# Four one-bank slots for ScalarE's ring and three for VectorE's in a gated cross-attention and mixture-of-experts block

## The chip, the cores and the metric

The kernel runs on one core of one Trainium2 chip. The metric is device time in microseconds (us) of one execution, the median of the runs shown. Engine names: TensorE (PE in the rows; its weight loads are PEld), VectorE (DVE), ScalarE (ACT), GpSimd (POOL), SyncE (SP, which issues most DMAs). PSUM, the memory that matmuls write, has eight banks here, each of 128 partitions x 512 float32.

## The reference

A block of a Flamingo-like model for 16 batches: 256 tokens x of width 128 attend to 1601 context rows of width 128, 16 heads of depth 8, and then go through a mixture of 8 experts (two chosen per token) with a shared expert. Cut to what matters:

```python
qh = split(layernorm(x) @ wq.T + wq_b); kh = split(ctx @ wk.T + wk_b); vh = split(ctx @ wv.T + wv_b)
logits = einsum('bhqd,bhkd->bhqk', qh, kh) / sqrt(8)
out = einsum('bhqk,bhkd->bhqd', softmax(logits), vh)
x = x + tanh(g_xattn) * (merge(out) @ dense_w.T + dense_b)
n = layernorm(x)
gate = normalised top-2 of sigmoid(n @ gate_W) * route_scale
expert_out = sum_e gate_e * (gelu(n @ W1[e] + b1[e]) @ W2[e] + b2[e])
x = x + tanh(g_ffn) * (expert_out + gelu(n @ Ws1 + bs1) @ Ws2 + bs2)
```

## The kernel before

**Steps.** The attention is cut into 32 steps, two for each batch, each of 8 heads (4 slots on either half of TensorE's rows, called sides 0 and 1: partitions 0 to 63 and 64 to 127). Queries and keys are held as sums of bfloat16 parts, laid out along 48 rows of each side, so that a bfloat16 matmul gives near float32 scores; three more rows carry the negated row maxima. Four steps make one round of the plan, since a chunk of the feed-forward part (512 tokens) belongs to two batches.

**Work of one step.** There are three streams.
- *Row scores* (`row_scores`, L1026): queries on the partitions, keys along the free axis, to get each query's maximum. 24 units of 512 keys and two short ones (65 keys of four heads) per step; a unit has two matmuls, one for each side, and fills a slot of two PSUM banks, b_ps[i][:, side, :]. VectorE takes the maximum of both sides in one reduction of 128 x 1024 (`maximum`, L1244; the short ones L1247, 128 x 520), and merges the runs at the end of the step (L1254 to L1266). The maxima are turned by TensorE (unit "T") and moved by DMA into the three extra rows before the step's scores are needed.
- *Scores* (`score_pair`, L1044): keys on the partitions, 13 tiles of 128 keys with 4 units each; a unit is one side, two heads, 2 x 256 queries, and fills one bank of a_ps. A pair makes two units, side 0 and side 1, of four matmuls; it waits until both banks are free. ScalarE takes the exponential of each unit (`exponential`, L773) into probs, a ring of eight.
- *Values* (`values`, L1062): float32 matmuls of probs with v_op, four column groups of 32, summed over the 13 tiles in the one bank o_ps. A half ("V") takes one column half of a tile, 256 columns; two halves that stand next to each other become a whole tile ("W") of 512 columns. The trace has two records for each float32 matmul, so a half or a whole has 8.

**PSUM.** AB = 3 banks are ScalarE's ring (a_ps), which scores share with all units that ScalarE reads: key and value projections ("k" L905, "v" L909), turned norms, gates, hidden units ("f", L898). One bank is o_ps. BB = 2 slots of two banks are VectorE's (b_ps): row scores, the dense output ("d"), and the feed-forward output ("y" and "c", L1003 to L1007), which use a part of one bank of a slot.

**Order.** PLAN, four strings, one for each phase of a round, gives the order of all this on every engine: P a pair of scores, S a row unit, V half a values tile, T the turn of the maxima, and small letters for the inserted units. `order` turns a string into events; `ring_a` gives each ScalarE unit its bank, in turn; `slots_b` gives each VectorE unit the slot that was used longest ago. TensorE, ScalarE and VectorE each walk through the same events in order. A unit waits on a counting semaphore until its bank was read (a_taken, b_taken); the reader waits on a_filled, b_filled. The row units run ahead: in step s those of step s + 1 and the first ten of step s + 2 are made. VectorE's other work (dense sums, gates in pieces of two behind each unit, statistics) is hung on the count of its units in a step.

The lines on which a slot's reuse rests:

```python
at[unit] = n                      # ring_a: ScalarE's ring
n += 2 if kind == "P" else 1
...
if at + 1 >= AB:                  # score_pair
    pe.wait_ge(a_taken, at + 2 - AB)
...
if B_FREE[unit] > 0:              # b_slot
    pe.wait_ge(b_taken, B_FREE[unit])
```

At the head, the row units of the first step run almost alone, with projections between them. At the tail, the last batch's values, dense part and the last feed-forward chunk follow each other (`last_output`).

## Time and profile before

| what | value |
|---|---|
| median of 3 runs | 1245.58 us (1245.38 to 1252.21) |
| profiled execution, span from first to last instruction | 1248.6 us, 31172 instructions |
| span against the median | 3.0 us above it |
| TensorE, VectorE, ScalarE busy | 1183.8, 1055.1, 1050.2 us |
| mean granted TensorE clock | 0.981 of full speed |
| step, from copy to copy of the outputs (L781), first at 106.4 us, last at 1221.4 | 31 in 1115.0 us, 35.97 each |

The page of the profile gives busy time for each engine, the chain of work that ended last, and groups of instructions. Matmuls are pipelined and their ends are modelled, so a record's length holds some 0.17 us of pipeline that the next one overlaps, and start to start is the better measure on TensorE. A window view gives the busy time of each engine in a stretch; a timeline gives instructions in order of time, with equal ones merged and the idle time before them in brackets.

### The profile page before, as it was taken

Reading aid. Unit: us, or ns where it says so; the run is one execution under the profiler, and the core shown is the slowest. Engines: PE = TensorE matmul, PEld = TensorE weight load, DVE = VectorE, ACT = ScalarE, POOL = GpSimd, SP = SyncE. Lnnn points to the kernel's source line nnn. Section 1 sums busy time; section 2 is a strip of 40 time slices with the busy share of each in tenths; the row PEclk is TensorE's granted clock in tenths of the full one; section 3 lists DMA queues with packets and bytes.
Section 4 is the critical chain, followed back from the end, with each engine's and each line's share of the span. In section 5 each row is a group of like instructions: output and inputs, shape, how many; then the busy total and the mean of one; then the engine's idle time right before and its main releaser. Section 6 shows DMA issues by size and latency. Waiting matters only on the chain.

```text
span 1248.6 us, 31172 instructions
## 1 busy us (share of the span) xinstructions
PE 1183.8 (95%) x12116; PEld 456.4 (37%) x12116; DVE 1055.1 (85%) x1346; ACT 1050.2 (84%) x1964; POOL 351.0 (28%) x359
## 2 busy tenths in 40 slices
PE   3888999989999999999999999999999999999988
PEld 1422333333434333343334433343333433343325
DVE  6898889989888998989898898989889898989503
ACT  1178879899998999989998899989999899988983
POOL 3461331505252143504324052521425032010100
PEclk7799989999999999999999999999999999999999
DMA  7795337463554545552564635545465535430100
GB/s 174 190 185 122 90 63 160 82 138 89 123 133 80 119 103 114 138 106 81 118 137 89 137 90 133 127 88 123 87 136 116 111 93 117 99 63 19 43 1 18
DMA packets 65573, 132.15 MB, mean 106 GB/s; under 512 B 13713, under 2 KB 40666, under 8 KB 62450
## 3 DMA queue, kind: packets, MB, share of 16 engines
q1 hardware_dynamic: 64494, 129.41, 46.3%
q8 instruction: 96, 1.57, 0.6%
q10 hardware_dynamic: 932, 0.75, 0.2%
q14 instruction: 51, 0.42, 0.1%
HBM read 86.58 MB, written 42.84 MB: 104 GB/s over the span
## 4 chain that ended last, share of the span: by engine, by line
PE 78%; DVE 11%; issue 5%; ACT 4%; DMA 1%; SPq 1%; POOL 0%; ACTq 0%; POOLq 0%; DVEq 0%
PE o_ps L1062 31%; PE a_ps L1044 18%; PE b_ps L1026 14%; DVE run_max L1244 8%; PE a_ps L909 5%; PE a_ps L905 3%; ACT probs L773 2%; PE b_ps L1003 2%; PE a_ps L898 2%; ACT L788 1%; PE b_ps L932 1%; PE a_ps L880 1%; PE a_ps L877 1%; PE a_ps L889 1%; ACT hid L822 1%
## 5 line engine op out<-in xcount | busy, mean ns | idle before, releaser
L773 ACT ACTIVATE probs<-a_ps 128x512 f32<-128x512 f32 (+1 forms) x1664 | 901.9, 595 | 107.5 <-PE a_ps L1044 93.0
L1244 DVE TENSOR_REDUCE run_max<-b_ps 128x2 f32<-128x1024 f32 x767 | 896.6, 1217 | 97.3 <-PE b_ps L1026 89.5
L1062 PE MATMUL o_ps<-probs,v_op 128*32 128x256 f32 (+1 forms) x5368 | 502.0, 445 | 1.3 <-ACT probs L773 0.6
L1044 PE MATMUL a_ps<-q_op,k_op 51*128 51x256 bf16 (+1 forms) x3328 | 326.9, 275 | 20.6 <-ACT probs L773 16.8
L1026 PE MATMUL b_ps<-k_op,q_op 48*128 48x512 bf16 x2046 | 313.7, 338 | 19.7 <-DVE run_max L1244 15.9
L1044 PEld LDWEIGHTS a_ps<-q_op,k_op 51*128 51x128 bf16 (+1 forms) x3328 | 107.7, 96 | 348.2 <-ACT probs L773 305.1
L1062 PEld LDWEIGHTS o_ps<-probs,v_op 128*32 128x32 f32 x5368 | 107.2, 108 | 184.0 <-issue 111.5
L1026 PEld LDWEIGHTS b_ps<-k_op,q_op 48*128 48x128 bf16 x2046 | 86.6, 94 | 139.5 <-DVE run_max L1244 82.1
L666 POOL TENSOR_TENSOR k_parts<-k_t,one 128x400 bf16<-128x400 f32 (+1 forms) x60 | 51.4, 856 | 241.1 <-ACT k_t L794 211.6
L677 POOL TENSOR_TENSOR rstd_q<-rstd_q,minus_half 128x4 f32<-128x4 f32 x8 | 8.7, 1083 | 271.8 <-DVE rstd_q L1141 271.8
L905 PE MATMUL a_ps<-kctx,wk_s 128*128 128x400 f32 (+3 forms) x128 | 61.7, 565 | 6.6 <-DMA bk_s<-bk 5.2
L799 ACT ACTIVATE v_op<-a_ps 128x512 f32<-128x512 f32 x64 | 32.9, 518 | 40.8 <-PE a_ps L909 37.9
L909 PE MATMUL a_ps<-wv_s,vctx 128*128 128x128 f32 (+1 forms) x416 | 64.1, 294 | 0.0
L909 PEld LDWEIGHTS a_ps<-wv_s,vctx 128*128 128x128 f32 (+1 forms) x416 | 51.5, 193 | 18.8 <-ACT probs L773 10.1
L668 POOL TENSOR_TENSOR k_t<-k_t,k_parts 128x400 f32<-128x400 f32 (+1 forms) x60 | 56.9, 948 | 4.7
L672 POOL TENSOR_TENSOR k_parts<-k_t,k_parts 128x400 bf16<-128x400 f32 (+1 forms) x60 | 53.6, 894 | 4.7
L670 POOL TENSOR_TENSOR k_parts<-k_t,one 128x400 bf16<-128x400 f32 (+1 forms) x60 | 51.0, 850 | 4.7
L794 ACT ACTIVATE k_t<-a_ps,bk_s 128x401 f32<-128x401 f32 (+2 forms) x64 | 38.5, 602 | 13.3 <-PE a_ps L905 12.8
L666 POOL TENSOR_TENSOR q_parts<-q_t,one 128x512 bf16<-128x512 f32 x7 | 7.3, 1039 | 133.2 <-ACT q_t L813 133.2
L1247 DVE TENSOR_REDUCE run_max<-b_ps 128x8 f32<-128x520 f32 x64 | 41.7, 693 | 3.4 <-PE b_ps L1026 3.2
L706 POOL TENSOR_TENSOR attn<-num,den_all 128x256 f32<-128x256 f32 x15 | 10.9, 728 | 112.5 <-DMA den_all<-r_dram 68.4
L712 POOL TENSOR_TENSOR hid<-hid,g_all 128x2048 f32<-128x2048 f32 x7 | 31.8, 4539 | 7.7 <-ACT hid_s L824 7.7
(131 smaller groups left out, 594.2 us busy)
## 6 DMA issues: line engine op xcount, KB each, us to landing
k_op<-k_dram SPq DMA_DIRECT2D x62, 400.2 KB, 6.5
k_dram<-k_parts SPq DMA_DIRECT2D x30, 600.4 KB, 6.4
vctx<-ctx_t SPq DMA_DIRECT2D x16, 800.5 KB, 4.4
k_op<-k_dram SPq DMA_DIRECT2D x62, 200.1 KB, 6.8
kctx<-ctx_t SPq DMA_DIRECT2D x15, 800.5 KB, 4.8
o_dram<-o_s SPq DMA_DIRECT2D x30, 256.0 KB, 2.1
g_all<-g_dram SPq DMA_DIRECT2D x14, 512.0 KB, 5.8
k_dram<-k_parts SPq DMA_DIRECT2D x30, 200.1 KB, 5.8
```

What stands on the lines that cost most here:

```text
L666: pool.tensor_tensor(parts[0], whole, ones(whole, slice(0, whole.shape[0])), ALU.mult).then_inc(chain, 1)
L668: pool.tensor_tensor(whole, whole, parts[0], ALU.subtract).then_inc(chain, 1)
L670: pool.tensor_tensor(parts[1], whole, ones(whole, slice(0, whole.shape[0])), ALU.mult).then_inc(chain, 1)
L672: pool.tensor_tensor(parts[2], whole, parts[1], ALU.subtract).then_inc(chain, 1)
L773: act.activation(probs[0:keys, unit % PB, :], a_ps[at % AB][0:keys, :], ACT.Exp, scale=SCALE).then_inc(a_taken, 1)
L905: last = pe.matmul(bank[:, 0:n_keys], wk_s[:, :], kctx[:, k0:k0 + n_keys], start=True, stop=True)
L909: last = pe.matmul(bank[0:KEYS[t], 128 * (t % 4):128 * (t % 4) + 128], vctx[:, 128 * t:128 * t + KEYS[t]], wv_s[:, :], start=True, stop=True)
L1026: last = pe.matmul(slot[:, side, to:to + n_keys], q_op[buf][rows, p, 128 * t:128 * t + 128], k_op[buf][rows, p, k0:k0 + n_keys], start=Tru ...
L1044: last = pe.matmul(a_ps[(at + side) % AB][0:KEYS[t], SEQ * a:SEQ * a + SEQ], k_op[buf][rows, slot, 128 * t:128 * t + KEYS[t]], q_op[buf][r ...
L1062: last = pe.matmul(o_ps[32 * j:32 * j + 32, cols], v_op[s // 2 % 2][0:KEYS[t], t, GP * (s % 2) + j, :], probs[0:KEYS[t], unit % PB, cols], ...
L1244: dve.tensor_reduce(run_max[:, t, :, p, c:c + 1].rearrange("q v o -> q (v o)"), slot[:, :, :], AX.X, ALU.max).then_inc(b_taken, 1)
L1247: dve.tensor_reduce(run_max[:, t, :, :, RUNS], slot[:, :, 0:GP * REST].rearrange("q v (p k) -> q v p k", p=GP), AX.X, ALU.max).then_inc(b_ ...
```

## The change

AB becomes 4 and BB 3, with one bank in each of b_ps's slots; o_ps stays. The eight banks are thus split 4 + 1 + 3 instead of 3 + 1 + 2 x 2.

Row scores are made by one side: a row unit becomes two halves (H), each with its own slot, wait, matmul and reduction of 128 x 512. VectorE so runs 1534 reductions of 512 columns where it ran 767 of 1024, and 128 short ones where it ran 64.

The plan has new letters. x is one score unit of one side with the row half of the other side between its two matmuls (event X); p is one score unit alone (U); P is still a pair; S is now two row halves, one after the other (H, H). All four strings are new. Over all steps the events are 88 P, 1258 X, 230 U and 406 H, where there were 832 P and 831 S; values are 345 W and 142 V, where there were 161 and 510. In the round's four phases there are now 12, 11, 8 and 12 whole tiles, where there were 7, 6, 2 and 5.

VectorE's side work is hung on counts of halves: dense sums' reciprocal at 18 (was 9), statistics at 4 (was 2), one gate piece behind each half (two behind each unit before). In the last steps only two of the three slots are used for units, since filler matmuls write the third; in `last_output` three of the four outputs stand in b_ps and the fourth in a bank of a_ps, with one more wait.

The core of the diff (of the plan, one string):

```diff
-AB, BB, PB = 3, 2, 8
+AB, BB, PB = 4, 3, 8
-    "PVSPVkSPSkPVVPkVPSVPSVPVPSVPSVPSVPSVPSfVPSVPSVPSVPSVPVSPSfffSSTffSPVdSVPSVPSVPSVPSVPSkSPVV",
+    "PpSpVVxppkxVkVxpVpppxVxVVppxkPSVVxxxVxxVVxxxVfxxVxxVPSVVxxxfdxxVVxSfPSVVTSpxfxxxVVSfSpxfxxxVVSkS",
...
+        elif letter in "px":
+            u = next(scores)
+            side = 1 - u % 2
+            n = next(maxima[side]) if letter == "x" else -1
+            if 0 <= s < STEPS and 0 <= n < SUNITS * STEPS:
+                events.append(("X", (u, side, n)))
+            elif 0 <= s < STEPS:
+                events.append(("U", u))
+            elif 0 <= n < SUNITS * STEPS:
+                events.append(("H", (side, n)))
...
         elif letter == "S":
-            n = next(maxima)
-            if 0 <= n < SUNITS * STEPS:
-                events.append(("S", n))
+            for side in range(2):
+                n = next(maxima[side])
+                if 0 <= n < SUNITS * STEPS:
+                    events.append(("H", (side, n)))
...
-        if kind in "AP":
-            at[unit] = n
-            n += 2 if kind == "P" else 1
+        if kind == "A":
+            at[unit], n = n, n + 1
+        elif kind == "P":
+            at["U", 2 * unit], at["U", 2 * unit + 1], n = n, n + 1, n + 2
+        elif kind in "UX":
+            at["U", unit if kind == "U" else unit[0]], n = n, n + 1
...
+            usable = range(BB if s < STEPS - 1 else BB - 1)
+            slot[unit] = min((i for i in usable if i != held), key=lambda i: last[i])
...
-        b_ps = [ctx.enter_context(nc.psum_tensor(f"b_ps{i}", [128, 2, 512], F32)) for i in range(BB)]
+        b_ps = [ctx.enter_context(nc.psum_tensor(f"b_ps{i}", [128, 512], F32)) for i in range(BB)]
...
+            def scores_ready(unit, n):
+
+                s, at = unit // UNITS, A_AT["U", unit]
+                if unit % UNITS == 0 and s < 4:
+                    pe.wait_ge(k_ones[s % 4], 32)
+                if unit % UNITS == 0:
+                    pe.wait_ge(m_in[s % 2], 16 * MAX_DMAS * (s // 2 + 1))
+                if at + n - 1 >= AB:
+                    pe.wait_ge(a_taken, at + n - AB)
+
+            def score_head(unit, a):
+
+                s, i, side = unit // UNITS, unit % UNITS, unit % 2
+                buf, t, slot = s % 4, i // GP, 2 * (i % GP // 2) + a
+                rows = slice(SIDE * side, SIDE * side + MROWS)
+                last = pe.matmul(a_ps[A_AT["U", unit] % AB][0:KEYS[t], SEQ * a:SEQ * a + SEQ],
+                                 k_op[buf][rows, slot, 128 * t:128 * t + KEYS[t]],
+                                 q_op[buf][rows, slot, :], start=True, stop=True)
+                if a == 1:
+                    last.then_inc(a_filled, 1)
...
+            def score_unit(unit, half=None):
+
+                scores_ready(unit, 1)
+                score_head(unit, 0)
+                if half is not None:
+                    row_scores(*half)
+                score_head(unit, 1)
...
-                    dve.tensor_reduce(run_max[:, t, :, p, c:c + 1].rearrange("q v o -> q (v o)"), slot[:, :, :],
+                    dve.tensor_reduce(run_max[:, t, side, p, c:c + 1], slot[:, :],
                                       AX.X, ALU.max).then_inc(b_taken, 1)
...
-                        if s % 2 == 0 and 1 <= s // 2 < BATCH and n == min(9, dense_at[0]):
+                        if s % 2 == 0 and 1 <= s // 2 < BATCH and n == min(DENSE_AT, dense_at[0]):
...
-                        for c, k in gates[:2]:
+                        for c, k in gates[:1]:
```

How TensorE's queue looks, in step 13 (the thirteenth after step 0), just behind the turn of the maxima. o_ps is the values' bank, a_ps the ring of ScalarE, b_ps VectorE's slots; q_op1, k_op1 are this step's operands, q_op3, k_op3 those of the step for which row scores are made. Before:

```order
L1062 MATMUL o_ps<-probs,v_op0 32x256 x4
L1044 MATMUL a_ps1<-q_op1,k_op1 128x256
L1044 MATMUL a_ps2<-q_op1,k_op1 128x256
L1044 MATMUL a_ps1<-q_op1,k_op1 128x256
L1044 MATMUL a_ps2<-q_op1,k_op1 128x256
L1026 MATMUL b_ps1<-k_op3,q_op3 128x512 x2
L1062 MATMUL o_ps<-probs,v_op0 32x256 x4
```

A half tile, a pair of scores in two banks, a row unit of both sides in one slot, and a half tile again. In TensorE's queue after the change, at the same place:

```order
L1084 MATMUL a_ps2<-q_op1,k_op1 128x256
L1065 MATMUL b_ps1<-k_op3,q_op3 128x512
L1084 MATMUL a_ps2<-q_op1,k_op1 128x256
L1084 MATMUL a_ps3<-q_op1,k_op1 128x256
L1065 MATMUL b_ps2<-k_op3,q_op3 128x512
L1084 MATMUL a_ps3<-q_op1,k_op1 128x256
L1117 MATMUL o_ps<-probs,v_op0 32x512 x4
L1084 MATMUL a_ps0<-q_op1,k_op1 128x256
L1065 MATMUL b_ps0<-k_op3,q_op3 128x512
L1084 MATMUL a_ps0<-q_op1,k_op1 128x256
```

Each score unit has its own bank, and the row half of the other side stands between its two matmuls; the values come as a whole tile behind several units. The rings turn through four and three banks.

VectorE's queue at the end of a step's row maxima, up to the merge (neg_max), before; run_max holds the maxima by run:

```order
L1244 TENSOR_REDUCE run_max<-b_ps1 128x2
L1244 TENSOR_REDUCE run_max<-b_ps0 128x2
L1247 TENSOR_REDUCE run_max<-b_ps1 128x8
L1247 TENSOR_REDUCE run_max<-b_ps0 128x8
L1254 TENSOR_REDUCE neg_max<-run_max 128x16
```

After the change:

```order
L1304 TENSOR_REDUCE run_max<-b_ps0 128x1
L1304 TENSOR_REDUCE run_max<-b_ps1 128x1
L1307 TENSOR_REDUCE run_max<-b_ps2 128x4
L1307 TENSOR_REDUCE run_max<-b_ps0 128x4
L1307 TENSOR_REDUCE run_max<-b_ps1 128x4
L1307 TENSOR_REDUCE run_max<-b_ps2 128x4
L1314 TENSOR_REDUCE neg_max<-run_max 128x16
```

Each reduction gives one side's maxima (one column, or four for the short runs) where it gave both sides' (two, or eight), and there are twice as many.

## Rows read from the trace of the kernel before

**Rows 1.** The page, busy time, share of the span and instructions of each engine.
```profile
PE 1183.8 (95%) x12116; PEld 456.4 (37%) x12116; DVE 1055.1 (85%) x1346; ACT 1050.2 (84%) x1964; POOL 351.0 (28%) x359
```

**Rows 2.** The page, the chain that ended last, shares of the span by engine.
```profile
PE 78%; DVE 11%; issue 5%; ACT 4%; DMA 1%; SPq 1%; POOL 0%; ACTq 0%; POOLq 0%; DVEq 0%
```

**Rows 3.** Windows of four steps each, busy us of every engine, seven in all.
```profile
core 0: us, PE busy (x) PEld busy (x) DVE busy (x) ACT busy (x) POOL busy (x), PEclk, DMA share, GB/s
538.00:682.00 144.00, 142.57 (x1491) 54.84 (x1484) 129.02 (x164) 130.20 (x244) 46.15 (x46) 1.00 0.51 113
...
sum 1008.00, PE 987.88 PEld 374.16 DVE 901.54 ACT 905.19 POOL 295.62; mean PE 141.13 PEld 53.45 DVE 128.79 ACT 129.31 POOL 42.23
```

**Rows 4.** Timeline, an ordinary stretch: start us, us, engine, line, operation, [idle before].
```profile
603.74 6.62 ACT L773 ACTIVATE probs<-a_ps 128x512 f32<-128x512 f32 x12
603.97 8.00 DVE L1244 TENSOR_REDUCE run_max<-b_ps 128x2 f32<-128x1024 f32 x7
604.38 0.12 PEld L1044 LDWEIGHTS a_ps<-q_op,k_op 51*128 51x128 bf16 x4 [0.52 <-ACT probs L773]
604.39 0.39 PE L1044 MATMUL a_ps<-q_op,k_op 51*128 51x256 bf16 x4
604.62 0.38 PE L1026 MATMUL b_ps<-k_op,q_op 48*128 48x512 bf16 x2
604.93 0.64 PE L1062 MATMUL o_ps<-probs,v_op 128*32 128x256 f32 x8
...
605.50 0.39 PE L1044 MATMUL a_ps<-q_op,k_op 51*128 51x256 bf16 x4
```

**Rows 5.** Timeline, a whole values tile and the scores behind it.
```profile
617.13 1.06 PE L1062 MATMUL o_ps<-probs,v_op 128*32 128x512 f32 x8
...
618.12 0.39 PE L1044 MATMUL a_ps<-q_op,k_op 51*128 51x256 bf16 x4
```

**Rows 6.** Groups by line and shape: count | busy us, mean ns | idle before.
```profile
L1244 DVE TENSOR_REDUCE run_max<-b_ps 128x2 f32<-128x1024 f32 x767 | 896.6, 1217 | 97.3 <-PE b_ps L1026 89.5
L773 ACT ACTIVATE probs<-a_ps 128x512 f32<-128x512 f32 x1536 | 833.1, 595 | 97.9 <-PE a_ps L1044 85.1
L1062 PE MATMUL o_ps<-probs,v_op 128*32 128x256 f32 x3712 | 298.5, 393 | 0.7 <-ACT o_s L781 0.4
L1062 PE MATMUL o_ps<-probs,v_op 128*32 128x512 f32 x1216 | 164.5, 610 | 0.0
L1247 DVE TENSOR_REDUCE run_max<-b_ps 128x8 f32<-128x520 f32 x64 | 41.7, 693 | 3.4 <-PE b_ps L1026 3.2
L1062 PE MATMUL o_ps<-probs,v_op 65*32 65x256 f32 x368 | 29.4, 391 | 0.0
L1062 PE MATMUL o_ps<-probs,v_op 65*32 65x512 f32 x72 | 9.6, 605 | 0.6 <-ACT probs L773 0.6
```

**Rows 7.** Timeline of VectorE, row maxima back to back.
```profile
405.18 8.01 DVE L1244 TENSOR_REDUCE run_max<-b_ps 128x2 f32<-128x1024 f32 x7 [0.53 <-PE b_ps L1026]
413.11 1.29 DVE L1247 TENSOR_REDUCE run_max<-b_ps 128x8 f32<-128x520 f32 x2
```

**Rows 8.** Who waited for whom: us in total, times, longest us.
```profile
PEld a_ps L1044 <- ACT probs L773: 305.1, 570, 1.7
ACT probs L773 <- PE a_ps L1044: 93.0, 232, 3.2
DVE run_max L1244 <- PE b_ps L1026: 89.5, 165, 2.1
```

**Rows 9.** Timeline of the last step, which has no row scores.
```profile
1200.37 0.39 PE L1044 MATMUL a_ps<-q_op,k_op 51*128 51x256 bf16 x4
...
1201.45 0.39 PE L1044 MATMUL a_ps<-q_op,k_op 51*128 51x256 bf16 x4
```

**Rows 10.** Windows of the head, where row maxima run almost alone, and the tail.
```profile
26.00:72.00 46.00, 36.90 (x225) 16.34 (x221) 41.37 (x50) 13.09 (x26) 19.66 (x21) 0.74 0.77 187
...
1178.00:1249.00 71.00, 59.04 (x566) 28.41 (x564) 13.55 (x46) 43.63 (x80) 4.98 (x2) 0.97 0.03 9
```

More of the change, by code:

```diff
@@ L107, in order @@
     count = {letter: sequence(letter, phase) for letter in "kvqfyc"}
-    scores = iter(range(SCORE_PAIRS * s, SCORE_PAIRS * (s + 1)))
+    scores = iter(range(UNITS * s, UNITS * (s + 1)))
     values = iter(range(2 * (KTILES * s - 1), 2 * (KTILES * (s + 1) - 1)))
-    maxima = iter(range(SUNITS * (s + 1) + S_AHEAD, SUNITS * (s + 2) + S_AHEAD))
+    maxima = [iter(range(SUNITS * (s + 1) + S_AHEAD, SUNITS * (s + 2) + S_AHEAD)) for side in range(2)]
     for letter in PLAN[phase]:
@@ L116, in order @@
             n = next(scores)
+            next(scores)
             if 0 <= s < STEPS:
-                events.append(("P", n))
+                events.append(("P", n // 2))
+        elif letter in "px":
[8 more added lines that the diff above has]
+                events.append(("H", (side, n)))
         elif letter == "V":
@@ L175, in with_more_maxima @@
     turn, last = ("A", ("T", s + 1, 0)), SUNITS * (s + 2) - 1
-    events, seen, due = [], 0, 0
+    events, seen, due, sides = [], 0, 0, [n, n]
+    every = 2 * (SUNITS // more)
     for kind, unit in ORDER[s]:
-        if kind == "S":
-            events.append(("S", n))
-            n, seen = n + 1, seen + 1
-            due += seen % (SUNITS // more) == 0 and seen // (SUNITS // more) <= more
+        if kind in "HX":
+            side = unit[-2]
+            events.append((kind, unit[:-1] + (sides[side],)))
+            sides[side], seen = sides[side] + 1, seen + 1
+            due += seen % every == 0 and seen // every <= more
         elif (kind, unit) != turn:
             events.append((kind, unit))
-            if kind == "P" and due:
-                events.append(("S", n))
-                n, due = n + 1, due - 1
-    events.insert(events.index(("S", last)) + 5, turn)
+        if kind in "PUX" and due and sides[0] == sides[1]:
+            for side in range(2):
+                events.append(("H", (side, sides[side])))
+                sides[side] += 1
+            due -= 1
+    at = max(i for i, (kind, unit) in enumerate(events) if kind in "HX" and unit[-1] == last)
+    events.insert(at + 5, turn)
     return events
@@ L239, in slots_b @@
     slot, free, own, last, held, n = {}, {}, {}, [0] * BB, None, 0
-    for kind, unit in [event for s in ORDER for event in ORDER[s]]:
-        unit = ("S", unit, 0) if kind == "S" else unit
-        if kind in "SBY":
-            slot[unit] = min((i for i in range(BB) if i != held), key=lambda i: last[i])
+    for s, kind, unit in [(s, *event) for s in ORDER for event in ORDER[s]]:
+        unit = ("S",) + unit[-2:] if kind in "HX" else unit
+        if kind in "HXBY":
+            usable = range(BB if s < STEPS - 1 else BB - 1)
+            slot[unit] = min((i for i in usable if i != held), key=lambda i: last[i])
             free[unit] = last[slot[unit]]
@@ L264, in score_done, with step_halves @@
 def score_done(unit):
-    return A_AT[unit // 2] + unit % 2 + 1
+    return A_AT["U", unit] + 1
+def step_halves():
+    first, last = {}, {}
+    for kind, unit in [event for s in ORDER for event in ORDER[s]]:
+        if kind in "HX":
+            s = unit[-1] // SUNITS
+            first.setdefault(s, unit[-2:])
+            last[s] = unit[-2:]
+    return first, last
+FIRST_HALF, LAST_HALF = step_halves()
 def b_done(kind, n, i=0):
@@ L847, in _ @@
                         exponential(2 * unit + 1)
+                    elif kind in "UX":
+                        exponential(unit if kind == "U" else unit[0])
                     elif kind == "A":
@@ L1022, in row_scores @@
                     parts = [(p, REST * p, RUN * RUNS, REST) for p in range(GP)]
+                rows = slice(SIDE * side, SIDE * side + ROWS)
                 for p, to, k0, n_keys in parts:
-                    for side in range(2):
-                        rows = slice(SIDE * side, SIDE * side + ROWS)
-                        last = pe.matmul(slot[:, side, to:to + n_keys], q_op[buf][rows, p, 128 * t:128 * t + 128],
-                                         k_op[buf][rows, p, k0:k0 + n_keys], start=True, stop=True)
@@ new lines, in row_scores @@
+                last.then_inc(b_filled, 1)
+            def scores_ready(unit, n):
[15 more added lines that the diff above has]
+                    last.then_inc(a_filled, 1)
@@ L1050, in values, with score_pair @@
+            def score_pair(n):
+                scores_ready(2 * n, 2)
+                for a in range(2):
+                    for side in range(2):
+                        score_head(2 * n + side, a)
+            def score_unit(unit, half=None):
[4 more added lines that the diff above has]
+                score_head(unit, 1)
             def values(n, sides):
```

107 lines of the change are left out of this document (49 added, 58 removed).

## The prediction

> **What bounds the kernel now.** I read the busy shares first, then the chain that ended last, then windows of four steps, then the timeline of an ordinary stretch, and the list of waits last. By the busy shares TensorE is at 95%, VectorE and ScalarE at 85 and 84% [rows 1]; the chain gives TensorE 78% of the span, VectorE 11%, ScalarE 4% [rows 2]. The steps repeat in fours, so a window of 144 us is the unit: TensorE is busy 142.6 of 144 us there, VectorE 129.0, ScalarE 130.2 [rows 3]. So the middle belongs to TensorE, and the two others have some 14 us of slack in 144, but no more.
>
> A busy TensorE also holds waits, so the timeline must say what its work is. In the ordinary stretch one turn is scores, row scores, half a values tile: starts at 604.39, 604.62, 604.93, and the next scores at 605.50 [rows 4]. A turn takes 1.11 us: 0.23 for the pair of scores, 0.31 for the row scores with the change over to values, 0.57 for the half tile. ScalarE does two exponentials in it (twelve in 6.62 us, 0.55 each), VectorE one row maximum (seven in 8.00 us; less the last one's length of 1.22 [rows 6], six steps of 1.13). All three are within 2% of each other here, so freeing one alone gives little. The same 1.08 us per pair stands in the last step, where there are no row scores [rows 9]: the three-bank ring makes that turn, since a pair can start only when the first exponential of the pair before has ended (exponential 0.59, scores 0.39, and two handovers). The reader is to see this in the waits: the score loads waited 570 times for ScalarE and ScalarE 232 times for scores [rows 8]. Each waits for the other.
>
> **The change part by part.** *Whole values tiles.* The order now holds 510 half tiles (4080 records of eight [rows 6]) and 161 whole ones (1288 of eight); after the change the plan gives 142 and 345. So 184 tiles become whole. A half lasts 0.57 to the next start [rows 4], a whole 0.99 [rows 5]: 2 x 0.57 - 0.99 = 0.15. Each also saves one change over from bfloat16 scores to float32 values, 0.31 - 0.23 = 0.08 [rows 4]. 184 x 0.23 = 42 us less on TensorE.
>
> *Interleaved units.* One X event is half a score unit (256 columns on one half of the array's rows), one side's row scores (512 columns on the other half), and the second 256. If the two halves of the array run independently, two X cost what a pair and a row unit cost, 0.23 + 0.23, and I take no difference. 230 units stand without row scores beside them; each leaves one half of the array idle for at most 0.23 / 2 = 0.11 us, 25 us in all, and nothing where two such neighbours of opposite sides overlap. I take the middle, 12. TensorE's net is 42 - 12 = 30 us of work less, and at its share of the chain, 78% [rows 2], -23 us.
>
> *VectorE.* 767 reductions of 1024 columns become 1534 of 512. The means are 1217 ns for 1024 columns and 693 for 520 [rows 6], so 1.04 ns a column, and 685 ns for 512. Back to back, a reduction starts 1.22 - 1.13 = 0.086 before the former ends [rows 4, 7], so a half costs 0.60, two cost 1.20 against 1.13: +0.067 x 767 = 51 us. The short last runs, halved too, add about 0.066 x 64 = 4. In all 55 us more work on VectorE. In the head the row maxima run almost alone (VectorE 41.4 of 46 us [rows 10]), and 28 of the units stand there: +2 on the path. Of the other 53 us I take VectorE's share of the chain, 11%: +6. The bounds are 0, all in its idle time, and +53. If each half paid its whole 0.685 instead, the pair would be +0.15 and the bill +118.
>
> A page of the Trainium skill puts a VectorE operation that reads PSUM at 120 cycles plus one for each element (VectorE: DVE Perf Modes, the section on the SBUF-source errata). By that estimate two halves cost 1.32 us against 1.19, +0.125 x 767 = 96 us. The rows show 1.13 for 1024 columns, less than the page's 1.19, so here part of the fixed cost overlaps the former instruction.
>
> *The ring.* With four banks and claims of one unit, the round trip of 1.08 to 1.11 us is spread over four units instead of two. What is left to gain is at most ScalarE's part of the chain, 4% of 1248.6, 50 us [rows 2], and at the least nothing. In ordinary turns VectorE's 1.20 now stands above the ring's 1.11, so the gain comes only behind inserted units (projections, feed-forward) and in the last two steps: 52 pairs at an estimated 0.1 (the turn of 1.08 [rows 9] less the 0.23 + 0.57 and two changes over of 0.08 that TensorE needs) are 5 us, and I take as much again for the rest: -10.
>
> *Slots.* Three one-bank slots hold 3 x 0.60 = 1.8 us of VectorE's work, two double ones held 2.26. What waits behind a full slot: the second half of the score unit stands behind the row scores in TensorE's queue, and ScalarE behind that. The moved gate, dense and statistics positions (the same number of units, counted in halves) cost nothing: their VectorE work is as before, covered by the ring of row scores, and about 1 us a step if not. The tail keeps its order: no row maxima there (VectorE 13.6 of 71 us [rows 10]).
>
> **Sum.** -23 + 2 + 6 - 10 = -25 us on the profiled span of 1248.6, which lies 3.0 above the median of the runs, 1245.58: 1245.6 - 25 = 1221 us. As a check by the other road: -25 us is about -2.9 for each window of 144, 141.1. VectorE's work there becomes 129.0 + 96 x 0.067 + 8 x 0.066 = 136.0, so it must be busy 96% where it is 90% now. This is the tightest step. At 94.4% (136.0 / 144) the gain is gone.
>
> **The rivals.**
> 1. *VectorE takes over as the bound (slower).* Scores and maxima are interlocked, the slots hold less, and a plain turn goes from 1.11 to 1.20. If it stays at today's share of 90%, a window takes 136.0 / 0.896 = 151.8, +7.8 x 7 = +55 us: 1300; at 92.5% it is 147.0, +21: 1267. It decides from 94.4% down. For it: it already runs back to back for long stretches [rows 4, 7]. Against: 89.5 us of its idle time waits for row scores [rows 8], and a more frequent, smaller supply is what the change brings. Chance 0.16. The rule of the page on DVE Perf Modes in the Trainium skill would put VectorE's work at 129.0 + 12 = 141 us a window, an estimate that leaves no gain even at 98% busy.
> 2. *The array's halves don't overlap when lengths differ (slower).* Each second score half then starts only when the row scores end, and an X costs 0.23 + 0.11 instead of 0.23 [rows 4]: about 0.1 x 1258 X events = +126 us, 1347. For it: in the trace both halves always run equal lengths. Against: the two sides of a pair start together, and its four weight loads are done in 0.12 us, while matmuls run [rows 4]. The Trainium skill (TensorE: Matmul & The Clock Gate, Part 3) says that weight loads overlap running matmuls only on other row groups, which would charge each X a load; the four loads in 0.12 us speak against that here. Chance 0.06.
> 3. *No change.* Single units, the late second half and VectorE's 55 us eat what the whole tiles give: 1233 to 1258, say 1245. Chance 0.18.
> 4. *All slack used.* Windows fall to VectorE's work plus 1%, 137.3: -6.7 x 7 = -47, with the last steps -5: 1193. For it: TensorE's need falls by about as much, and the ring is gone. Against: no engine but TensorE comes near 99% now. Chance 0.12.
>
> **How the numbers follow.** The forecast, 1221, has 0.48, with its own range of 1205 to 1233. A measurement of this kernel can tell about 1% from no change, 12.5 us. Faster by more: 0.48 + 0.12 = 0.60; within: 0.18; slower: 0.16 + 0.06 = 0.22. The range of 8 in 10 takes in the fourth rival's 1193 and the milder half of the first: 1192 to 1265.
>
> **What would show it.** Right: values nearly all as 512-column records; the waits of score loads for ScalarE far below 305 us; a 512-column reduction near 0.685 long and 0.60 apart; VectorE at 95% or more in the middle windows, which shorten to 141; two X events starting 0.45 to 0.46 apart where nothing waits. Wrong: VectorE idle before row maxima at 90 us or more with windows of 145 and up (rival 1); the second score half starting only at the end of the row scores (rival 2); reductions 0.68 apart; windows unchanged with TensorE waiting for row slots.

## The result and the profile after

The changed kernel takes 1341.88 us (median of 4 runs, 1340.06 to 1344.69), the kernel before 1248.15 (four runs beside it): ratio 1.0752, 95% interval 1.072 to 1.0783. It is slower by 94 us; the forecast was 1221, and the range ended at 1265.

The page of the changed kernel, busy time of the engines, and shares of the chain that ended last:

```profile
PE 1244.1 (93%) x10646; PEld 490.8 (37%) x10646; DVE 1117.4 (83%) x2179; ACT 1090.0 (81%) x2020; POOL 352.5 (26%) x359
...
PE 63%; DVE 12%; ACT 10%; issue 7%; DMA 5%; SPq 2%; POOL 1%; ACTq 0%; POOLq 0%; DVEq 0%
```

Against [rows 1, 2]: TensorE's share of the chain fell from 78 to 63%, and ScalarE, DMA and "issue" (time in which an engine waited for nothing that the profile shows) came in its place. ScalarE has 56 instructions more though no function was added; that is the first thing to follow up. The second is TensorE's clock:

```profile
core 0: 1342.9 us, clock 0.949
```

It was 0.981 before. Each stretch of these two traces has the full clock or half of it, so by the two means TensorE stood at the lower level for about 137 us, before for 47 (an estimate). It is busy for 60 us more [rows 1], though its work, as shown below, fell.

One round of four steps, cut where ScalarE copies a step's output, first of the changed kernel, then of the kernel before (columns as in [rows 3]):

```profile
537.50:577.70 40.20, 38.23 (x331) 15.64 (x327) 34.68 (x71) 32.65 (x64) 18.02 (x20) 0.92 0.40 100
577.70:612.50 34.80, 34.76 (x345) 16.16 (x342) 32.77 (x62) 28.43 (x57) 0.00 (x0) 1.00 0.59 131
612.50:665.20 52.70, 44.81 (x339) 14.96 (x338) 38.09 (x79) 46.51 (x75) 16.96 (x19) 0.90 0.34 73
665.20:698.70 33.50, 33.06 (x317) 13.57 (x313) 32.54 (x58) 29.76 (x61) 11.39 (x8) 1.00 0.55 115
```

```profile
503.60:539.00 35.40, 35.29 (x352) 13.60 (x346) 32.51 (x44) 31.62 (x61) 17.94 (x20) 1.00 0.42 91
539.00:574.70 35.70, 35.69 (x394) 15.60 (x390) 31.52 (x38) 30.59 (x59) 0.00 (x0) 1.00 0.57 128
574.70:614.70 40.00, 39.07 (x394) 13.18 (x394) 35.77 (x55) 37.29 (x69) 19.12 (x21) 1.00 0.43 97
614.70:648.90 34.20, 33.82 (x376) 13.12 (x372) 30.27 (x32) 31.50 (x62) 9.08 (x6) 1.00 0.59 133
```

Two steps of four became a little shorter (34.8 and 33.5 for 35.7 and 34.2). The first became 4.8 us longer and the third, which holds most Gelu units of the feed-forward, 9 to 13: in the six rounds of the middle together +26 and +60 us, against -6 and -3 in the two others. The first step's end moved by 7.5 us, and the rest, 10, is in the first steps and the last ones. So the question is what two places hold.

**The third step: table loads.** Groups by line of ScalarE, table loads of the changed kernel, then of the kernel before:

```profile
L810 ACT ACT_TABLE_LOAD x35 | 44.9, 1283 | 0.6
...
L859 ACT ACT_TABLE_LOAD x21 | 26.9, 1283 | 0.4
```

```profile
L788 ACT ACT_TABLE_LOAD x8 | 10.3, 1283 | 0.1
...
L773 ACT ACT_TABLE_LOAD x7 | 9.0, 1283 | 0.1
```

ScalarE's timeline in the third step after the change:

```profile
649.31 1.28 ACT L859 ACT_TABLE_LOAD   x1
650.61 0.69 ACT L859 ACTIVATE hid<-a_ps,b_s 128x512 f32<-128x512 f32 x1
651.31 1.28 ACT L810 ACT_TABLE_LOAD   x1
652.61 1.57 ACT L810 ACTIVATE probs<-a_ps 128x512 f32<-128x512 f32 x3
654.20 1.28 ACT L859 ACT_TABLE_LOAD   x1
655.50 0.69 ACT L859 ACTIVATE hid<-a_ps,b_s 128x512 f32<-128x512 f32 x1
656.20 1.28 ACT L810 ACT_TABLE_LOAD   x1
```

The order of the third step used to hold its Gelu units side by side ("fffSSTff"). The new string puts exponentials between them, and each change of function costs a load of 1.28 us: in all 72 loads for 16, 72 us more work on the engine (in e1 below, which has 16 loads again, it is busy for 71 us less). The Trainium skill (ScalarE: Activation LUTs, "What ACT_TABLE_LOAD costs") has 1283 ns for one load, as the rows do. The Trainium skill adds a drain there, 2.66 us for a whole switch of sets; here the rows differ, with 0.02 us between an exponential and the load behind it and 0.02 from the load to the next function. The Trainium skill (ScalarE: Activation LUTs, "Table sets: the hidden batching unit") asks for all calls of one set to stand together. By that rule the new string was readable as a cost from the diff alone.

**The first step: keys that come late.** SyncE's queue (SPq) and TensorE's first key projection, around the start of a first step (698.7):

```profile
692.01 3.80 SPq L488 DMA_DIRECT2D q_op<-nm_t  x6
...
695.86 0.44 SPq L611 DMA_DIRECT2D kctx<-ctx_t  x1
...
701.21 0.91 PE L944 MATMUL a_ps<-kctx,wk_s 128*128 128x401 f32 x2 [1.94 <-DMA kctx<-ctx_t]
...
702.59 1.94 PE L1117 MATMUL o_ps<-probs,v_op 128*32 128x512 f32 x8
```

Windows around it:

```profile
698.00:702.00 4.00, 2.06 (x19) 0.79 (x11) 2.50 (x5) 2.51 (x5) 0.00 (x0) 1.00 1.00 347
702.00:706.50 4.50, 4.50 (x26) 1.46 (x25) 2.52 (x4) 2.93 (x6) 3.43 (x4) 0.62 0.23 78
706.50:711.00 4.50, 4.50 (x40) 1.53 (x39) 4.26 (x8) 3.79 (x8) 3.30 (x5) 1.00 0.60 193
```

The turn T of the maxima now stands later in the fourth step. SyncE issues the six transfers of the maxima first, and the load of the context rows for the keys is behind them in its queue, 695.86. TensorE waits 1.94 us for it, is busy for 2.06 of 4 us, and then runs at a granted clock of 0.62 on average, that is, mostly at the lower of its two levels (1.2 of 2.4 GHz): a whole values tile takes 1.94 us where [rows 5] has 0.99.

**What came out as computed.** Groups by line of VectorE, then its timeline in an unbroken stretch:

```profile
L1304 DVE TENSOR_REDUCE run_max<-b_ps 128x1 f32<-128x512 f32 x1536 | 958.6, 682 | 120.5 <-PE b_ps L1065 110.4
L1307 DVE TENSOR_REDUCE run_max<-b_ps 128x4 f32<-128x260 f32 x128 | 46.4, 420 | 3.4 <-PE b_ps L1065 3.4
```

```profile
689.56 7.36 DVE L1304 TENSOR_REDUCE run_max<-b_ps 128x1 f32<-128x512 f32 x12
```

A half lasts 682 ns (685 forecast), and twelve take 7.36 us: eleven steps of 0.607, where most records one by one start 0.598 apart (0.60 forecast). The Trainium skill (VectorE: DVE Perf Modes, the section on the SBUF-source errata) gives 120 cycles plus one an element for a PSUM operand, an estimate of 0.66 us; the length agrees within 4%, but back to back 0.06 of it is hidden. Interleaved units, TensorE:

```profile
698.44 0.28 PE L1084 MATMUL a_ps<-q_op,k_op 51*128 51x256 bf16 x1
698.44 0.39 PE L1065 MATMUL b_ps<-k_op,q_op 48*128 48x512 bf16 x1
...
698.56 0.38 PE L1084 MATMUL a_ps<-q_op,k_op 51*128 51x256 bf16 x2
...
698.67 0.38 PE L1065 MATMUL b_ps<-k_op,q_op 48*128 48x512 bf16 x1
...
698.89 0.38 PE L1065 MATMUL b_ps<-k_op,q_op 48*128 48x512 bf16 x1
```

Row scores start 0.23 and 0.22 apart with two score halves in each gap: two X in 0.45, as forecast; the second rival is out. The waits after the change, against [rows 8]:

```profile
PEld a_ps L1084 <- ACT probs L810: 329.0, 464, 1.8
...
PEld b_ps L1065 <- DVE run_max L1304: 117.3, 239, 1.7
DVE run_max L1304 <- PE b_ps L1065: 110.4, 135, 3.3
ACT probs L810 <- PE a_ps L1084: 94.0, 171, 2.1
```

None of these got shorter. The score loads were to wait far less than 305 us for ScalarE.

**TensorE's time, taken apart.** To separate its work from its waits I cut its records into groups of neighbouring scores and row scores (up to the next other matmul) and added up, from start to next start, what goes to groups and what to values. In both kernels the group without a wait follows one line: 0.105 us for the group plus 0.1085 for each unit and each half of a row unit (2 + 2: 0.539; 3 + 3: 0.756; 2 + 0: 0.322; a short half counts as 0.57, since two units and two short halves take 0.446). Where the number is odd, one half of the array stays idle for one of them, 0.11 more (4 + 3: 0.970). What else lies above the line is wait:

```
                                values  groups  above the line  number of groups
before                           463.0   498.2       56.0            831
after                            445.8   588.7      162.9            673
three faults mended (e6)         431.3   561.4      136.5            664
e6, lighter row maxima (e11)     433.2   524.2       99.3            664
before with whole tiles (e8)     452.7   574.1      147.0            687
```

TensorE's work did fall: 463.0 - 433.2 = 30 us on values in e11, whose mean clock is 0.978, and with the mended order 167 groups fewer at 0.105, 17 us; 88 odd groups take 10 back. The changed kernel's wait in groups is 107 us higher less these 10. Before, the 554 ordinary groups (2 + 2) stood only 0.013 us above the line on average.

### The profile page after: what moved, and what is told of

It reads as the page before. It is cut to its first block, busy times and chain, and to the rows that moved or that the text cites. A ratio compares the mean times of both kernels' runs of the same rounds, so it can differ in the third digit from the quotient of the medians.

```text
span 1342.9 us, 29120 instructions
## 1 busy us (share of the span) xinstructions
PE 1244.1 (93%) x10646; PEld 490.8 (37%) x10646; DVE 1117.4 (83%) x2179; ACT 1090.0 (81%) x2020; POOL 352.5 (26%) x359
## 4 chain that ended last, share of the span: by engine, by line
PE 63%; DVE 12%; ACT 10%; issue 7%; DMA 5%; SPq 2%; POOL 1%; ACTq 0%; POOLq 0%; DVEq 0%
PE o_ps L1117 23%; PE a_ps L1084 13%; PE b_ps L1065 12%; DVE run_max L1304 9%; ACT probs L810 5%; PE a_ps L948 4%; PE a_ps L944 3%; ACT L810 3%; DMA kctx<-ctx_t 2%; PE b_ps L1043 2%; SPq L488 2%; DMA den_all<-r_dram 1%; ACT L859 1%; PE a_ps L919 1%; PE b_ps L971 1%
## 5 line engine op out<-in xcount | busy, mean ns | idle before, releaser
L1304 DVE TENSOR_REDUCE run_max<-b_ps 128x1 f32<-128x512 f32 x1536 | 958.6, 682 | 120.5 <-PE b_ps L1065 110.4
L810 ACT ACTIVATE probs<-a_ps 128x512 f32<-128x512 f32 (+1 forms) x1664 | 874.7, 603 | 132.9 <-PE a_ps L1084 94.0
L1084 PE MATMUL a_ps<-q_op,k_op 51*128 51x256 bf16 (+1 forms) x3328 | 480.5, 278 | 38.8 <-ACT probs L810 24.8
L1065 PE MATMUL b_ps<-k_op,q_op 48*128 48x512 bf16 (+1 forms) x2048 | 500.6, 346 | 15.2 <-DVE run_max L1304 7.8
L1117 PE MATMUL o_ps<-probs,v_op 128*32 128x512 f32 (+2 forms) x3896 | 475.4, 562 | 1.5 <-ACT probs L810 1.3
L1084 PEld LDWEIGHTS a_ps<-q_op,k_op 51*128 51x128 bf16 (+1 forms) x3328 | 184.2, 97 | 444.2 <-ACT probs L810 329.0
L1065 PEld LDWEIGHTS b_ps<-k_op,q_op 48*128 48x128 bf16 x2048 | 155.9, 95 | 158.0 <-DVE run_max L1304 117.3
L1117 PEld LDWEIGHTS o_ps<-probs,v_op 128*32 128x32 f32 (+1 forms) x3896 | 78.7, 109 | 114.6 <-issue 66.5
L1307 DVE TENSOR_REDUCE run_max<-b_ps 128x4 f32<-128x260 f32 x128 | 46.4, 420 | 3.4 <-PE b_ps L1065 3.4
L810 ACT ACT_TABLE_LOAD x35 | 44.9, 1283 | 0.6
L743 POOL TENSOR_TENSOR attn<-num,den_all 128x256 f32<-128x256 f32 x15 | 10.9, 728 | 128.3 <-DMA den_all<-r_dram 124.9
L937 PE MATMUL a_ps<-xn_t_f,w_s 128*128 128x512 f32 x64 | 38.9, 701 | 0.7
```

The costliest lines, as they stand in the source:

```text
L810: act.activation(probs[0:keys, unit % PB, :], a_ps[at % AB][0:keys, :], ACT.Exp, scale=SCALE).then_inc(a_taken, 1)
L1065: last = pe.matmul(slot[:, to:to + n_keys], q_op[buf][rows, p, 128 * t:128 * t + 128], k_op[buf][rows, p, k0:k0 + n_keys], start=True, sto ...
L1084: last = pe.matmul(a_ps[A_AT["U", unit] % AB][0:KEYS[t], SEQ * a:SEQ * a + SEQ], k_op[buf][rows, slot, 128 * t:128 * t + KEYS[t]], q_op[bu ...
L1117: last = pe.matmul(o_ps[32 * j:32 * j + 32, cols], v_op[s // 2 % 2][0:KEYS[t], t, GP * (s % 2) + j, :], probs[0:KEYS[t], unit % PB, cols], ...
L1304: dve.tensor_reduce(run_max[:, t, side, p, c:c + 1], slot[:, :], AX.X, ALU.max).then_inc(b_taken, 1)
L1307: dve.tensor_reduce(run_max[:, t, side, :, RUNS], slot[:, 0:GP * REST].rearrange("q (p k) -> q p k", p=GP), AX.X, ALU.max).then_inc(b_take ...
```

## The experiments

Theory T: the table loads make most of the loss. K: the late keys do. V: VectorE, with halves and one-bank slots, is the new bound. R: whole tiles starve the three-bank ring. The times of steps below are medians over the six rounds of the middle, and an experiment's ratio is to the kernel before.

**e1, e3: Gelu together; then the keys early too.**

```diff
-    "...VfxxVxxVPSVVxxxfdxxVVxSfPSVVTSpxfxxxVVSfSpxfxxxVVSkS",
+    "...VfxxVxxVPSVVxxxdxxVVxPSVVTSfSffSfSfpxxxxVVpxxxxVVSkS",
```

```diff
+                (load of the keys' context rows)
                 if 0 < s + 1 < STEPS:
                     move_maxima(sp, s + 1)
-                (load of the keys' context rows)
```

> Computes the whole reference. The changed kernel with the five hidden units of a chunk (ScalarE's Gelu) next to each other in the plan's third string, row halves between them, and no exponential between them. Theory T (table loads): the changed kernel has 72 activation table loads where the kernel before has 16, since each Gelu now stands between exponentials; 56 fewer at 1.28 us give -72 us, and some more for the clock: about 1268 us, 16 table loads, the third step of a round near 40 us instead of 49. Rival V (VectorE with halved reductions is the bound): the loads were covered, at most -20 us, 1320.

> Computes the whole reference. As e1, and SyncE issues the load of the next keys' context ahead of moving the turned maxima instead of behind it. Theory K (late keys): the first step of a round is 40 us instead of 35.4 because its first key projection waits for this load, and TensorE's clock falls after the wait; with the load early, seven such steps lose 3 to 5 us each: -20 to -35 us against e1, about 1240. Rival V: VectorE is the bound there too, no change against e1 within 5 us.

e1: 1327.76 us, ratio 1.0591 (1.0524 to 1.0659); 16 table loads as before, but the third step fell only from 49.0 to 45.8, and the first stayed at 39.2. T alone missed its time by 60 us; 14 us less lies within the rival's 20. e3: 1301.71, 1.0414 (1.0354 to 1.0475); the first step is 35.62 in each round of the middle, 0.2 above the kernel before. K is shown: 26 us between the medians. The key projections' own waits for the load were 10.9 us in all in e1 and are gone in e3; the mean granted clock rose from 0.950 to 0.963 with them, by the same estimate 133 us at the lower level for 96.

**e4: only the Gelu units spread, in the kernel before.**

```diff
-    "...VPVSPSfffSSTffSPVdSVPSVPSVPSVPSVPSkSPVV",
+    "...VPVSPSfSSTSPfVdSVPfSVPSfVPSVPfSVPSkSPVV",
```

> Computes the whole reference. The kernel before, with its slots and reductions, but the hidden units in the third string one by one behind pairs of scores. Theory T: 56 more table loads, +66 to +75 us, 1315 to 1322, at one time 72 loads. Rival V: slack of ScalarE (14 of 144 us) takes most of them, +20 us or less.

1333.81, 1.0667 (1.061 to 1.0724): +83 us for 56 loads, 1.48 each, in the kernel that had no other fault, and more than T's range. The third step goes from 39.6 to 51.6. That a load cost more than its 1.28 goes with TensorE's mean clock, 0.951 for 0.981.

**e5: the changed kernel's slots with the order of before.**

```diff
-PLAN (the four new strings)
+PLAN (the four strings of before)
```

> Computes the whole reference. The changed kernel's slots (four for ScalarE, three of one bank for VectorE, halved reductions) with the plan of the kernel before: pairs of scores, both row halves one behind the other, half values tiles as before, hidden units together. It prices the slots alone. Theory T and K: the slots are not what made it slow; VectorE's 55 us more work and the looser ring nearly cancel, 1245 to 1265. Rival V: VectorE is the bound at 1.20 us a turn, 26 turns in 32 steps: +55 us and more, 1300.

1347.53, 1.0775 (1.0716 to 1.0833). An ordinary turn of it:

```profile
560.48 0.39 PE L1084 MATMUL a_ps<-q_op,k_op 51*128 51x256 bf16 x4
...
560.70 0.47 PE L1065 MATMUL b_ps<-k_op,q_op 48*128 48x512 bf16 x2
...
561.10 0.64 PE L1117 MATMUL o_ps<-probs,v_op 128*32 128x256 f32 x8
...
561.67 0.39 PE L1084 MATMUL a_ps<-q_op,k_op 51*128 51x256 bf16 x4
```

The turn is 1.19 us where [rows 4] has 1.11: two reductions of 0.60. And the two halves of a row unit no longer start together, since each waits for its own slot: of the neighbouring row matmuls 349 of 807 start within 20 ns of each other, before 766 of 809. A round of four steps (columns as in [rows 3]):

```profile
509.80:546.30 36.50, 35.37 (x375) 14.39 (x374) 32.06 (x58) 31.57 (x62) 9.42 (x6) 1.00 0.57 126
546.30:586.10 39.80, 37.35 (x350) 14.36 (x347) 35.27 (x71) 31.70 (x61) 17.94 (x20) 1.00 0.37 82
586.10:625.20 39.10, 38.79 (x393) 16.97 (x390) 32.73 (x64) 30.72 (x59) 0.00 (x0) 0.94 0.54 117
625.20:671.60 46.40, 45.44 (x391) 15.32 (x391) 36.61 (x79) 37.46 (x67) 18.65 (x21) 0.90 0.37 83
```

The slots by themselves, without any gain of the new order, cost some 97 us, more than V forecast. But VectorE is busy for 136.7 of 161.8 us here (84%), so its whole time is not the bound. By the groups, TensorE's wait is 104 us more than before: 28 in the 554 ordinary groups (0.603 for 0.552), and 49 in the 60 that have a pair and two row units (1.62 for 0.81). Two row units need four halves' slots; two double slots held four halves, three single ones hold three. No run separates the halved reductions from the smaller store of slots.

**e8: whole tiles alone, in the kernel before** (273 for 161, three-bank ring).

```diff
-...PSVPSV...
+...PSPSVV...
```

> Computes the whole reference. The kernel before, slots and reductions untouched, with two turns of scores, row scores, half a tile made into scores, row scores, scores, row scores, whole tile, wherever two such turns stand together: 273 whole tiles instead of 161. It prices whole tiles where TensorE is the bound. By the prediction's term: 112 x 0.23 = 26 us less for TensorE, at 78% of the chain -20 us, 1227. Rival R (the three-bank ring's round trip of 1.08 to 1.11 us makes the turn, not TensorE's work): a whole tile between two pairs makes ScalarE wait, 0 to +20 us.

1315.15, 1.0519 (1.0486 to 1.0552): 65 us slower, so both forecasts missed, R's by its size. There are fewer groups and less time on values, and 91 us more wait. The 144 groups of two pairs and two row units hold it: 1.62 us where the line has 0.97, 94 us in all. Who was waited for, where [rows 8] has 305.1:

```profile
PEld a_ps L1044 <- ACT probs L773: 421.8, 567, 1.7
```

So with three banks R's mechanism holds. With four banks and light row maxima (e11) most of the 206 groups of 3 + 3 run at 0.76, without a wait; the fourth bank is paid with VectorE's double slots.

**e6, e9: the dense unit later too; and the same with Gelu apart.** e6 moves the turn, the dense unit and the Gelu units of e3; e9 keeps the changed kernel's Gelu units, with the keys early and the dense unit later.

```diff
-    "...VxxVPSVVxxxdxxVVxPSVVTSfSffSfSfpxxxxVVpxxxxVVSkS",    e3
+    "...VxxVPSVVxxxxxVVxPSTSfSfdfSfSfVVpxxxxVVpxxxxVVSkS",    e6
+    "...VxxVPSVVxxxfxxVVxSfPSVVTSpxfdxxxVVSfSpxfxxxVVSkS",    e9
```

> Computes the whole reference. As e3, with the dense unit of the third string moved from in front of the hidden units to between them, and one whole values tile from ahead of them to behind them. Theory D (the third step still waits for things placed too early): in e3 TensorE's queue stood at the dense output until its chain of den, two DMAs and the product had ended, and stood idle after the hidden units for want of exponentials; with both moved the third step goes from 46 to 40 or 41 us, 7 x 5.5 = -38 us: about 1263. Rival V (VectorE is the bound there as well): the third step stays within 1 us of 46.

> Computes the whole reference. The changed kernel with the early key load of e3 and the dense unit later, but the hidden units one by one between exponentials, as the change has them. Against e6 it prices the table loads alone. Theory T: 56 loads at 1.28 us, +72 us and more, 1335 and up. Rival: they hide behind VectorE in the slack that its bound leaves ScalarE, +30 us or less.

e6: 1280.82, 1.024 (1.0199 to 1.0282). The third step came from 46.8 to 44.1, and 21 us came back: half of what D has. e9: 1317.97, 1.0551 (1.0508 to 1.0594), between its two theories. So here the 56 loads cost 37 us, 0.66 each, together with the turn and the values tiles that stand elsewhere in e6's string; by this price about half of each load is covered. e6's round:

```profile
519.70:555.30 35.60, 35.60 (x331) 15.02 (x326) 34.48 (x71) 32.26 (x65) 17.93 (x20) 1.00 0.42 94
555.30:590.10 34.80, 34.76 (x345) 16.16 (x342) 32.82 (x62) 28.43 (x57) 0.00 (x0) 1.00 0.58 131
590.10:635.00 44.90, 41.17 (x335) 14.08 (x335) 37.64 (x79) 36.24 (x67) 17.06 (x19) 0.96 0.37 86
635.00:668.70 33.70, 33.27 (x316) 13.62 (x314) 32.83 (x59) 29.72 (x61) 11.30 (x8) 1.00 0.61 136
```

VectorE is at 97, 94 and 97% in the three steps without Gelu, and 137.8 of 149.0 us in the round. Yet these three steps are not longer than before: 104.1 us together by the medians, 105.3 in the kernel before. The third step is what is still long, 44.1 for 39.6, with VectorE at 85%; the first step's end is 7.8 later than before (114.2 for 106.4).

**e10: more row units between e6's Gelu units.**

```diff
-    "...xPSTSfSfdfSfSfVVpxxxxVVpxxxxVVSkS",
+    "...xPSTSfSSfSdfSSfSfVVpxxppVVpxxppVVSk",
```

> The kernel with keys early, exponentials of the Gelu stretch together and the dense unit late (1280.8 us), with row scores moved in the order of every fourth step: three more whole row units stand between the Gelu units, six single units of the later part of that step lose theirs. Theory A (what is left there is that VectorE runs empty while TensorE does feed-forward: it was idle 5.0 of 43.3 us in that step): VectorE's idle time falls to 2 to 3 us, the step to 41 or 42, the kernel to 1262 to 1272. Theory B (TensorE bounds the Gelu stretch, each unit there is on the path): the stretch grows by three times 0.4 us and the later part gives back about the same; step 43 to 44.5, kernel 1278 to 1288.

1302.2, 1.0402 (1.0368 to 1.0436): both theories missed. The Gelu stretch of a third step, one of two in the middle that take 50 us where the others take 45 to 47:

```profile
621.00:624.00 3.00, 1.47 (x26) 0.59 (x18) 2.77 (x10) 2.34 (x5) 0.00 (x0) 1.00 0.97 141
624.00:628.00 4.00, 3.55 (x9) 0.86 (x9) 1.61 (x5) 2.46 (x4) 0.00 (x0) 0.51 0.99 135
628.00:632.00 4.00, 3.64 (x7) 0.94 (x7) 2.55 (x5) 0.75 (x2) 0.00 (x0) 0.50 0.13 40
632.00:636.00 4.00, 3.43 (x10) 1.33 (x10) 2.64 (x5) 0.71 (x2) 0.00 (x0) 0.71 1.02 225
```

TensorE, busy for 1.47 of the 3 us ahead of the turn of the maxima, falls to the lower clock and stays there for 8 us and more, in which two matmuls of a hidden unit take 2.1 us (1.1 at full clock). The row loads' waits for VectorE's slots rose from 120 to 138 us in all, and VectorE's idle time in the third step from 6.5 to 9.6 us (medians). Whether the third step of e6 could be mended by another order stays open.

**e7, e11: lighter row maxima in e6** (480, then 384 of 512 columns are read).

```diff
-                    dve.tensor_reduce(run_max[:, t, side, p, c:c + 1], slot[:, :],
+                    dve.tensor_reduce(run_max[:, t, side, p, c:c + 1], slot[:, 0:384],
```

> As e6, but each full reduction reads 480 of its 512 columns, so the row maxima leave out 32 of every 512 keys; all else is as in e6. It takes from VectorE what halving the reductions cost it (0.033 us a half at 1.04 ns a column, 0.067 a pair, 51 us in all). Theory V: VectorE is the bound in three of four steps, and 24 of them at 48 x 0.033 = 1.6 us give -38 us against e6, with the third kind of step a little too: -38 to -50 us. Rival P (TensorE's chain share, as the prediction had it): VectorE's work is on the path at 11% only, -6 to -10 us.

> The same 1280.8 us kernel; each full row maximum reads 384 of the 512 columns of its slot (the maxima of the other 128 are left out), so VectorE has about 0.13 us less per reduction, some 190 us in all. Reading 480 gave 13.5 us back for about 50 us less work. Theory V (VectorE bounds the steps without Gelu): their 35.6, 34.8 and 33.7 us fall by 2 to 4 us each, to where ScalarE (28 to 32 us busy) or TensorE takes over, VectorE's share there falls below 88%, and the kernel is at 1190 to 1225. Theory Q (another limit, the round trip of the score slots or TensorE, stands less than half a microsecond a step below VectorE): no step falls by more than 1.3 us, kernel 1240 to 1262.

e7: 1267.31, 1.0133 (1.0094 to 1.0171), 13.5 us back for some 50 less work: between V and P, and nearer to P. So with as much work off VectorE as the halves put on it, the order of e6 is still slower than the kernel before. e11: 1244.88, 0.9952 (0.9934 to 0.9971), 36 us back for 183 less. The page, busy time, of e11:

```profile
PE 1177.1 (95%) x10646; PEld 493.8 (40%) x10646; DVE 932.9 (75%) x2179; ACT 1010.3 (81%) x1964; POOL 351.3 (28%) x359
```

The steps without Gelu fell by only 0.5 us each (35.61 to 35.07, 34.83 to 34.25, 33.66 to 33.17), so something else stands there half a microsecond below VectorE: Q, in these steps and in time. The end of the first step came 9.6 us earlier (114.2 to 104.6), as row maxima run almost alone ahead of it, the six third steps of the middle took 10 us less together, and the other steps of these rounds 11.

**e12, e13: which engine is next.** On e11, exponentials over 448 of 512 columns; or the second side's values over 128 of 256 columns.

```diff
+                cols = slice(0, 448 if unit >= PB else 512)
```

```diff
-                cols = slice(SEQ * sides[0], SEQ * (sides[-1] + 1))
+                cols = slice(SEQ * sides[0], SEQ * (sides[-1] + 1) - (128 if t and sides[-1] else 0))
```

> The kernel whose row maxima read 384 of 512 columns (1244.9 us), with each exponential over 448 of the 512 columns (the last 64 of a unit's probabilities keep an older value; the first eight units are whole): ScalarE has about 0.067 us less per unit, some 110 us in all. With VectorE light its steps still took 35.07, 34.25 and 33.16 us. Theory S (ScalarE and the handovers of the score slots to and from it set those steps now): half or more of the 110 comes back, the steps without Gelu fall by 1.5 to 2.5 us each, kernel 1180 to 1205. Theory T (TensorE's own sequence, about 1.75 us for three interleaved units and a whole tile, sets them): under 15 us, kernel 1230 to 1248. Theory M (a step is a chain of stretches with different limits): 25 to 45 us, 1200 to 1220.

> The kernel whose row maxima read 384 of 512 columns (1244.9 us), with the value products of the second side over 128 of its 256 columns behind the first tile of a step (128 columns of the output miss those tiles): TensorE has about 0.25 us less per whole tile or second half, some 104 us in all. Theory S (ScalarE and the handovers of the score slots): under 20 us comes back, kernel 1225 to 1245. Theory T (TensorE's own sequence): half or more, the steps without Gelu fall by 1.5 to 2.5 us each, 1180 to 1200. Theory M (stretches with different limits): 25 to 45 us, 1200 to 1220.

Both leave out a part of the result, so they only price an engine. e12: 1242.68, 0.9933 (0.9915 to 0.9951): 2 us back, though ScalarE's busy time fell by 77. e13: 1202.02, 0.9619 (0.9603 to 0.9635): 43 back where TensorE's time on values fell by 72 (433.2 to 360.9), the three steps at 33.02, 32.23 and 31.49. ScalarE is not the limit (S is out); TensorE is, with 0.6 of what it was spared (the steps fell as T has them; the time is at the low end of M's). So two engines stand close together in e6's steps without Gelu: VectorE, and half a microsecond a step below it TensorE.

## Why the prediction was wrong

Where the 94 us come from, by ratios on 1249 us: keys early and the dense unit later, -25 (1.0752 to 1.0551, e9); Gelu together and what else e6 moves, -39 (to 1.024, e6); +30 is left. The parts depend on the order in which they are taken: Gelu alone gave 14 (e1), while the keys still came late, the early keys 26 (e3), and the later dense unit 21 (e6). By steps, what is left stands in the third steps (+28 in the six rounds of the middle) and in the head (+8); the three other steps of a round are 6 us shorter in all. Of these 30, VectorE's added work explains about 13.5 (e7). What else makes e6's third step long stays open.

1. *Moved units "cost nothing".* This step failed, and with 64 of the 94 us it is the largest miss: a term put at nothing. I counted the moved units of the gate, the dense part and the statistics by VectorE's work, and never read the new strings as ScalarE's and SyncE's queues. On ScalarE the Gelu units came to stand between exponentials: 56 loads, 37 us here, 83 in the kernel before (e4). On SyncE the load of the keys' context rows fell behind the transfers of the maxima: 26 us (e3). The dense unit stood too early in TensorE's queue: with the turn moved too, 21 us (e6). The first two could be read from the strings and from `move_maxima` without any figure of the hardware; the table loads could also be priced, as the trace of before has 16 of them.
2. *Whole tiles, -42, and single units, +12: 30 us less work, -23 on the path.* The work came out nearly as computed: 30 us less on values and 17 on groups (28 and 15 forecast for 184 tiles), and 10 more for single units, 0.11 for each of 88 odd groups (12 forecast). The conversion failed: 78% of a gain in work was to come off the time, as TensorE held 78% of the chain. It held it because it hardly waited (0.013 us in an ordinary group). The change took that away: about 97 us of wait came in, 71 in e6. Alone, the whole tiles cost 65 (e8).
3. *VectorE, 55 us more work, +8 on the path.* Its size was right (0.682 and 0.60), its share too small: as much work taken off e6 gives 13.5 back (e7), where the sum had 8 and the upper bound was 55. The head's part was mis-sized: +7.5 for +2. What failed here is the next term, *Slots*, which got no price: with the old order the slots cost 97 (e5), which I read as halves that wait singly and as two row units in a row that find three slots for four halves.
4. *The ring, -10.* In the last step e6 shows 29.7 us for 32.8, so a gain of 3 is there, and in the changed kernel itself (32.8) none. In the middle no gain shows: the waits of score loads for ScalarE did not fall (329 for 305).
5. *Rival 1* (VectorE takes over, 0.16) has e6's numbers: 149.0 us in its round with VectorE at 92.5%, for 147.0 at 92.5% in its text, and 1280.8 in its 1267 to 1300. That is in part luck: it makes the plain steps longer, and these are 1.2 us shorter in a round, VectorE busy up to 97%; the third step is 4.5 longer. That the faults of point 1 come on top was in no rival, and so 1341.9 lay outside the range, near the second rival's price for a reason that was not that rival's.

## What to carry to other kernels

When a table of order is rewritten, read the new order once for each engine and each queue: what changes function on ScalarE, and what a load is queued behind on the engine that issues it. A share of the chain converts a gain into time only until the next engine, so add up every engine's work in a step after the change and take the largest: e6's steps without Gelu are within 3 to 6% of VectorE's busy time. And count what a store of slots holds in units of work: here three halves where it was four. The gain in TensorE's work is real, but taking back VectorE's 51 us is not enough (1.0133, e7): only with row maxima lighter still is the same order level with the kernel before (0.995, e11).

## What the runs showed of the hardware

- Interleaved units cost TensorE 0.1085 us for each unit and each half of a row unit, though their matmuls are of unequal lengths (256 and 512 columns), and 0.105 us for each group; an odd number in a group costs 0.11 more.
- A table load lasts 1283 ns wherever it stands, with 0.02 us to the function on either side, but cost 1.48 us of time in the kernel before (e4) and 0.66 in the mended order (e9 against e6, which moves a few other units too).
- Late loads cost a step more than their wait: waits of 10.9 us in all (e1) cost 26 (e3). Behind one of 1.94 us in the changed kernel TensorE's granted clock was 0.62 on average for 4.5 us. In e10 a stretch in which TensorE was busy for half of 3 us was followed by 8 us at 0.5.
